# Attention values with the probabilities as the loaded operand, cross scores eight heads at a time, and a scheduler with other step costs

## The chip, the cores and the metric

The kernel runs on one core of one Trainium2 chip, as one launch. The metric is the device time of that core in microseconds (us). The core has four compute engines that run their own instruction streams and meet only at semaphores: TensorE (PE), VectorE (DVE), ScalarE (ACT) and GpSimd (POOL); SyncE (SP) only issues DMAs here.

## The reference

One decoder block on `x` (64 sequences of 256 tokens, 256 features) and a context (64 x 120 x 256), all float32, 16 heads of 16 features:

1. `x += local_attention(layernorm(x))`: each token sees the 7 tokens around it.
2. `x += cross_attention(layernorm(x), ctx)`: softmax of q·k/4 over 120 context keys, then the values.
3. `y = layernorm(x); y += causal_attention(rmsnorm(y))`: 256 x 256 scores per head, upper triangle masked.
4. `x += y + moe(rmsnorm(y))`: a 256 to 1024 to 256 network with silu, times the sum of the normalised top-2 gate weights.

For heads h and queries q the part that is touched by the change is `out[q,h,:] = sum_k exp(s[k,q,h]) v[k,h,:] / sum_k exp(s[k,q,h])` of steps 2 and 3.

## The kernel before, in words

The 64 sequences go through five lanes (`LANES`), each with its own SBUF tiles. `sequence_parts` lists the steps of one sequence: name, engine, a cost in us, a lag, what it follows, what it takes (`single`: one of four PSUM banks; `quad`: the other four banks together; `prob`: one of three probability buffers). `Plan` plays these costs through once, on the host, for all 64 sequences, and so fixes the order of the steps on each engine; older sequences go first, by `SENIORITY` us per sequence. At run time every engine walks its list in that order and waits on semaphores; the costs have no other effect than the order and the buffers.

In a cross or causal layer a sequence goes through: `project` q, k, v; `max` (scores queries-first, for the row maxima; DVE reduces them); `round_max`, `shift`; then for each group g of four heads `scores` (L678 and L683: keys-first scores, on four 32-row parts of the array at once, plus the shift by the maxima; ACT writes exp of them to `prob`, L839; POOL masks the causal ones, L967), and `values`. `values` (L699) loads V as the stationary operand, 32 columns (16 features, a column of ones for the row sum, padding) into each of four 32-column parts of the array, and streams the probabilities of four heads, 256 queries wide, so its result is features-first. ACT copies it to `rest` (L844); when the four groups are done, `untangle` (L710) transposes it back, eight 128x128 transposes per layer, and DVE divides by the row sums (L1081, L1082). `turn_out` (L724) and `project_out` (L733) follow.

A float32 matmul appears in the trace as two LDWEIGHTS and two MATMUL records, a transpose or a bfloat16 matmul as one of each. The whole array and its 32-row or 32-column parts are used in turn by the steps that PE goes through. The gate of step 4 (`gate`, L742) is the one place where a 128x128 float32 operand is loaded to have only a few columns (8) streamed against it.

Steps on PE are issued in the order of `plan.order["PE"]`; a step's semaphore wait holds all that stands behind it.

Of the kernel before, what the change touches and what calls it, by code (L numbers as in the profile page):

```python
# [7 lines left out]
P = 128  # L8
LANES = 5
HD = 16  # L10
# [8 lines left out]
SLOT = 32  # L19
VW = HD + 1  # L20
PROBS = 3
# [43 lines left out]
SENIORITY = 30.0  # L65


def sequence_parts(T, C):
# [12 lines left out]
    loaded = part("load", (), "SP", 2 * DMA_ISSUE, [], [("lane", ())], lag=2.6)  # L81
    done = loaded
    for layer in (LOCAL, CROSS, CAUSAL):
        a = part("moments", (layer,), "DVE", 1.03, [done])
        a = part("moments", (layer,), "POOL", 3.13 if layer == CAUSAL else 1.6, [a])
        normed = part("norm", (layer,), "ACT", 2.03 if layer == CAUSAL else 1.09, [a])
        added = [part("norm", (layer,), "POOL", 1.41, [normed])] if layer < CAUSAL else []
        turned = through("turn", (layer,), 0.44, "ACT", 0.59, [normed])
        if layer == LOCAL:
            rows, sent, fetched, before = {}, {}, {}, []  # L90
            for w in "kvq":
                pe = part("project_rows", (w,), "PE", 1.73, [turned, *before], [("single", ("project_rows", (w,)))])
                before = [pe]
                rows[w] = part("project_rows", (w,), "DVE", 0.69, [pe], (), [("single", ("project_rows", (w,)))])
                if w != "q":
                    sent[w] = part("send", (w,), "SP", DMA_ISSUE, [rows[w]], lag=2.0)
            for w in "kv":
                fetched[w] = part("fetch", (w,), "SP", DMA_ISSUE, [sent[w]], [(w + "_window", ())], lag=4.5)
            ready, reduced = [rows["q"], fetched["k"]], []
            for c, (w, b, first, n) in enumerate(CHUNKS):  # L100
                if c == DOTS:
                    a = part("window_max", (), "DVE", 1.39, reduced[-1:])
                    a = part("window_exp", (), "ACT", 0.39, [a])
                    ready = [part("window_sum", (), "DVE", 1.34, [a]), fetched["v"]]
                pool = {("k", 3): 1.82, ("k", 2): 1.28, ("v", 6): 2.52, ("v", 5): 2.15}[w, n]
                dve = {("k", 3): 0.95, ("k", 2): 0.68, ("v", 6): 0.85, ("v", 5): 0.735}[w, n]
# [7 lines left out]
        else:  # L114
            source = turned
            if layer == CROSS:
                source = through("turn_ctx", (), 0.23, "ACT", 0.36, [loaded])
            operands = [through("project", (layer, "q"), 1.73, "ACT", 1.68 if layer == CROSS else 1.18, [turned]),
                        through("project", (layer, "k"), 0.87 if layer == CROSS else 1.73, "ACT", 0.61, [source])]
            valued = through("project", (layer, "v"), 0.87 if layer == CROSS else 1.73, "DVE",  # L120
                             0.42 if layer == CROSS else 0.74, [source])
            last = []
            for f, (tb, ms, keys) in enumerate(max_fills(layer, T, C)):
                pe = 1.2 if layer == CROSS else 2.0 if tb == 0 else 1.4
                step = ("max", (layer, f))
                a = part(*step, "PE", pe, operands, [("quad", step)])
                last = [part(*step, "DVE", 2.05 if layer == CROSS else 2.2, [a, *last], (), [("quad", step)])]
            a = part("round_max", (layer,), "DVE", 0.61, last)
            shifted = through("shift", (layer,), 0.12, "DVE", 0.27, [a])
            drained, weighted = [], []  # L130
            for g in range(4):
                step = ("scores", (layer, g))
                a = part(*step, "PE", 0.65 if layer == CROSS else 1.0, [shifted],
                         [("quad", step), ("prob", (layer, g))])
                a = part(*step, "ACT", 1.03 if layer == CROSS else 1.5, [a], (), [("quad", step)])
                if layer == CAUSAL:
                    a = part(*step, "POOL", 1.2, [a])
                step = ("values", (layer, g))
# [4 lines left out]
            attended = None  # L143
            for tb in range(2):
                attended = through("untangle", (layer, tb), 0.44, "DVE", 0.7, drained,
                                   also=[attended] if attended else [])
        a = through("turn_out", (layer,), 0.44, "ACT", 0.66 if layer == LOCAL else 0.59, [attended])
        done = through("project_out", (layer,), 1.73, "DVE", 0.69, [a], also=added)
    a = part("moments", (3,), "DVE", 1.03, [done])
    a = part("moments", (3,), "POOL", 1.57, [a])  # L150
    normed = part("norm", (3,), "ACT", 0.9, [a])
    added = part("norm", (3,), "POOL", 1.27, [done])
    turned = through("turn", (3,), 0.44, "ACT", 0.59, [normed])
    gated = ("gate", (), "PE")
    a = through("gate", (), 0.8, "DVE", 0.64, [turned])
    a = part("gate", (), "ACT", 1.24, [a])
    weighed = part("weigh", (), "DVE", 0.95, [a])
    ups = []
    for m in range(4):
        pe = part("up", (m,), "PE", 1.73, [turned] + ([gated] if m > 1 else []), [("single", ("up", (m,)))])  # L160
        a = part("up", (m,), "ACT", 0.6, [pe] + ups[-2:-1])
        ups.append(part("up", (m,), "DVE", 0.69, [a] + ups[-1:], (), [("single", ("up", (m,)))]))
    done = through("down", (), 6.91, "DVE", 0.87, ups[-1:], also=[weighed, added])
# [26 lines left out]
class Plan:  # L190
# [3 lines left out]
    def __init__(self, N, T, C):  # L194
# [12 lines left out]
        last = {}  # L207
        missing = {(n, i): len(p.after) for n in range(N) for i, p in enumerate(parts)}
# [11 lines left out]
        while True:  # L220
            for e in engines:
                if e not in idle:
                    continue
                for entry in ready[e]:
                    _, n, i = entry
                    p = parts[i]
                    if all(free[kind] for kind, _ in p.takes):
# [8 lines left out]
                        events.setdefault(round(now + p.busy, 4), []).append(("free", n, i))  # L236
                        events.setdefault(round(now + p.busy + p.lag, 4), []).append(("seen", n, i))
# [34 lines left out]
def decoder(nc, t, out):  # L272
# [8 lines left out]
    with ExitStack() as ctx:  # L281
# [44 lines left out]
        acc = [rest[s][:].rearrange("p a b t -> p (a b) t") for s in range(LANES)]  # L326
# [206 lines left out]
        with nc.Block(no_gpsimd_drain=True) as block:  # L533
# [45 lines left out]
            def _(pe):  # L579
# [7 lines left out]
                for name, seq, args in plan.order["PE"]:  # L587
# [81 lines left out]
                    elif name == "scores":  # L669
                        L, g = args  # L670
                        m, e = divmod(g, 2)
# [3 lines left out]
                        for n, (key0, keys, q0, qs, col) in enumerate(key_blocks(L, T, C)):  # L675
                            for r in range(4):
                                rows = slice(32 * r, 32 * r + 32)
                                nc.tensor.matmul(ps[0:keys, first + r, col:col + qs], kT[s][rows, m, key0:key0 + keys],  # L678
                                                 qT[s][e][rows, m, q0:q0 + qs], start=(n == 0), stop=False,
                                                 tile_position=(32 * r, 0), skip_group_check=True)  # L680
                            for r in range(4):
                                rows = slice(32 * r, 32 * r + 32)
                                last = nc.tensor.matmul(ps[0:keys, first + r, col:col + qs], pick[rows, g, 0:keys],  # L683
                                                        nmaxT[s][rows, q0:q0 + qs], start=False, stop=True,
                                                        tile_position=(32 * r, 0), skip_group_check=True)
                        last.then_inc(filled[b], 1)
                    elif name == "values":
                        L, g = args
                        blocks = key_blocks(L, T, C)
                        wait_taken(pe, "project", seq, L, "v")  # L690
                        if L == CAUSAL:
                            pe.wait_ge(masked[s], reached["masked", "scores", seq, (L, g)])
                        else:
                            wait_taken(pe, "scores", seq, L, g)
                        b = bank(name, seq, args)
                        pr = prob_of(seq, L, g)
# [473 lines left out]
```

## Time and profile before

| | |
|---|---|
| median of 3 runs | 4562.63 us (4554.41 to 4563.38) |
| the profiled execution | 4559.31 us, its span 4557.6 us |
| PE MATMUL records | 37952, busy 4115.0 us (90%) |
| DVE, ACT, POOL busy | 2720.4, 1881.6, 2401.0 us |
| mean granted TensorE clock | 0.954 of full |

"Busy" is the union of an engine's records; those of PE overlap, as a matmul's record covers its way through the array. How long a step holds PE is therefore read as the time from its first record's start to the next step's first start, not as the sum of durations. The granted clock has two levels, 1.0 (2.4 GHz) and 0.5 (1.2 GHz).

### The profile page before, as it was taken

How to read it: one execution, taken by the hardware profiler on the slowest of the kernel's cores; microseconds unless marked ns; L12 is line 12 of the kernel's file. 1: busy time of each engine (PE TensorE's matmuls, PEld its weight loads, DVE VectorE, ACT ScalarE, POOL GpSimd, SP SyncE). 2: the span in 40 equal slices, each digit the busy share in tenths (PEclk: the TensorE clock that was granted, in tenths of full speed). 3: DMA queues.
4: the chain of work that ended last, by engine and by line, in shares of the span. 5: the costliest groups of instructions: out<-in, count | busy, mean ns of one | idle time of the engine just before them, and what ended most of it. 6: DMA issues, size and time to landing. Idle time of an engine off the chain costs nothing.

```text
span 4557.6 us, 92958 instructions
## 1 busy us (share of the span) xinstructions
PE 4115.0 (90%) x37952; PEld 3118.6 (68%) x38016; DVE 2720.4 (60%) x5137; ACT 1881.6 (41%) x3649; POOL 2401.0 (53%) x2898
## 2 busy tenths in 40 slices
PE   4799999999999999989989999999999998999987
PEld 4577766667677667667667677766676776676665
DVE  4657556556566566566565575565565665665642
ACT  1344443443443444444435334434444434444442
POOL 4655455555555555555555554555554555555511
PEclk8799999999999999999999999999999999999998
DMA  4110111111111111111111101111111111111000
GB/s 140 47 59 31 55 55 41 54 38 51 59 36 55 56 36 53 59 36 53 59 36 53 59 30 51 58 43 54 37 52 59 36 53 59 36 53 59 32 6 6
DMA packets 87129, 221.29 MB, mean 49 GB/s; under 512 B 8316, under 2 KB 53688, under 8 KB 70328
## 3 DMA queue, kind: packets, MB, share of 16 engines
q1 hardware_dynamic: 86712, 215.34, 13.8%
q8 instruction: 310, 5.08, 0.5%
q14 instruction: 107, 0.88, 0.1%
HBM read 164.92 MB, written 50.39 MB: 47 GB/s over the span
## 4 chain that ended last, share of the span: by engine, by line
PE 73%; DVE 12%; ACT 5%; DMA 5%; issue 2%; POOL 2%; SPq 0%; DVEq 0%; POOLq 0%
PE ps L761 10%; PE ps L630 9%; PE ps L678 8%; PE ps L614 7%; PE ps L733 7%; PE ps L699 7%; PE ps L649 5%; PE ps L752 5%; PE ps L636 4%; DVE nmax L1064 3%; DMA y<-in_ctx 3%; PE ps L596 2%; PE ps L710 2%; DMA out<-x 2%; PE ps L656 2%
## 5 line engine op out<-in xcount | busy, mean ns | idle before, releaser
L956 POOL TENSOR_TENSOR chunks<-v_windows,xT 128x560 f32<-128x560 f32 (+1 forms) x384 | 859.9, 2268 | 410.0 <-DVE xT L1041 286.6
L839 ACT ACTIVATE prob<-ps 120x1024 f32<-120x1024 f32 (+1 forms) x512 | 633.4, 1237 | 978.8 <-PE ps L683 973.0
L1064 DVE TENSOR_REDUCE nmax<-ps 128x16 f32<-128x1920 f32 (+2 forms) x320 | 713.8, 2231 | 108.3 <-PE ps L656 67.5
L951 POOL TENSOR_TENSOR chunks<-rest,k_windows 128x512 f32<-128x512 f32 (+1 forms) x384 | 551.2, 1453 | 223.6 <-issue 70.4
L678 PE MATMUL ps<-held 32*120 32x256 f32 (+2 forms) x6144 | 479.7, 394 | 107.9 <-DVE nmax L1064 69.5
L761 PE MATMUL ps<-w_down,held 128*128 128x256 f32 x2048 | 495.7, 404 | 75.8 <-DVE held L1109 75.8
L967 POOL TENSOR_SCALAR_AFFINE_SELECT prob<-prob 128x512 f32<-128x512 f32 x512 | 312.9, 636 | 406.8 <-ACT prob L839 406.4
L761 PEld LDWEIGHTS ps<-w_down,held 128*128 128x128 f32 x2048 | 412.1, 203 | 152.4 <-DVE held L1109 88.8
L752 PE MATMUL ps<-xT,w_up 128*128 128x256 f32 x2048 | 472.6, 384 | 12.1 <-ACT xT L802 12.1
L678 PEld LDWEIGHTS ps<-held 32*120 32x120 f32 (+1 forms) x6144 | 255.0, 191 | 276.2 <-issue 230.9
L752 PEld LDWEIGHTS ps<-xT,w_up 128*128 128x128 f32 x2048 | 382.3, 191 | 66.5 <-ACT xT L802 18.2
L649 PE MATMUL ps<-held 32*128 32x128 f32 (+2 forms) x8192 | 374.4, 314 | 46.2 <-DVE nmax L1064 27.9
L699 PE MATMUL ps<-prob,va 120*32 120x256 f32 (+2 forms) x6144 | 398.6, 364 | 2.2 <-issue 2.0
L649 PEld LDWEIGHTS ps<-held 32*128 32x128 f32 x8192 | 285.3, 187 | 138.7 <-issue 111.4
L902 POOL TENSOR_SCALAR ms<-mv 128x2 f32<-128x2 f32 x192 | 41.8, 218 | 629.0 <-DVE mv L1002 622.2
L1021 DVE TENSOR_REDUCE xT<-chunks 128x32 f32<-128x512 f32 (+1 forms) x384 | 291.4, 766 | 127.5 <-POOL chunks L951 127.3
L1021 DVE TENSOR_REDUCE held<-chunks 128x80 f32<-128x560 f32 (+1 forms) x384 | 291.0, 767 | 126.7 <-POOL chunks L956 126.2
L844 ACT COPY rest<-ps 128x256 f32<-128x256 f32 x512 | 188.9, 371 | 198.5 <-PE ps L699 197.5
L699 PEld LDWEIGHTS ps<-prob,va 120*32 120x32 f32 (+1 forms) x6144 | 150.0, 110 | 171.4 <-issue 119.3
L881 ACT ACTIVATE rest<-ps 128x512 f32<-128x512 f32 x256 | 151.9, 593 | 276.0 <-PE ps L752 212.6
L802 ACT COPY xT<-ps 128x512 f32<-128x512 f32 x256 | 148.3, 591 | 220.8 <-PE ps L596 220.8
L1093 DVE TENSOR_TENSOR x<-x,ps 128x512 f32<-128x512 f32 x128 | 87.9, 687 | 251.3 <-PE ps L733 250.6
(139 smaller groups left out, 7039.1 us busy)
## 6 DMA issues: line engine op xcount, KB each, us to landing
k_windows<-passed_k SPq DMA_DIRECT2D x64, 1024.0 KB, 5.1
v_windows<-passed_v SPq DMA_DIRECT2D x64, 1024.0 KB, 4.9
x<-in_x SPq DMA_DIRECT2D x64, 256.0 KB, 2.9
passed_k<-rest SPq DMA_DIRECT2D x64, 256.0 KB, 2.0
passed_v<-held SPq DMA_DIRECT2D x64, 256.0 KB, 4.0
out<-x SPq DMA_DIRECT2D x64, 256.0 KB, 2.2
y<-in_ctx SPq DMA_DIRECT2D x64, 120.0 KB, 2.7
w_up<-in_up SPq DMA_DIRECT2D x1, 1024.0 KB
```

The source lines that it names most:

```text
L614: last = nc.tensor.matmul(ps[:, b, tb * D:(tb + 1) * D], tokens, W[f"local_{w}"][:, k, :], start=(k == 0), stop=(k == 1))
L630: last = nc.tensor.matmul(ps[:, b, m * n:(m + 1) * n], wt[:, k, m * P:(m + 1) * P], src[:, k, 0:n], start=(k == 0), stop=(k == 1))
L649: last = nc.tensor.matmul(ps[:, first + r, place * keys:(place + 1) * keys], qT[s][e][rows, m, tb * P:(tb + 1) * P], kT[s][rows, m, 0:keys ...
L678: nc.tensor.matmul(ps[0:keys, first + r, col:col + qs], kT[s][rows, m, key0:key0 + keys], qT[s][e][rows, m, q0:q0 + qs], start=(n == 0), s ...
L699: last = nc.tensor.matmul(ps[SLOT * j:SLOT * (j + 1), b, q0:q0 + qs], va[s][0:keys, kb, VW * (4 * g + j):VW * (4 * g + j) + SLOT], pr[0:ke ...
L752: last = nc.tensor.matmul(ps[:, b, m * T:(m + 1) * T], w_up[:, k, (2 * m2 + m) * P:(2 * m2 + m + 1) * P], xT[s][:, k, :], start=(k == 0), ...
L761: last = nc.tensor.matmul(ps[:, b, tb * D:(tb + 1) * D], hid[s][:, m, tb * P:(tb + 1) * P], w_down[:, m, :], start=(m == 0), stop=(m == F ...
L839: nc.scalar.activation(dst[0:keys], ps[0:keys, first:first + 4, 0:dst.shape[2]], ACT.Exp, scale=SCALE).then_inc(emptied[b], 1)
L951: last = nc.gpsimd.tensor_tensor(chunk_of(c).rearrange("p (j d) -> p j d", d=D), q_row, window("k", (b + first) * D, (D, n), (1, D)), ALU. ...
L956: last = nc.gpsimd.tensor_tensor(chunk_of(c).rearrange("p (h i j) -> p h i j", i=HD, j=WINDOW), window("v", b * D + first * HD, (HD, n), ( ...
L1021: nc.vector.tensor_reduce(to, chunk_of(c).rearrange("p (x i) -> p x i", i=width), AX_X, ALU.add).then_inc(reduced[s], 1)
L1064: nc.vector.tensor_reduce(dst, src, AX_X, ALU.max, negate=True).then_inc(emptied[b], 1)
```

## The change

- `values` is one step per half m of the heads (eight heads) and no longer one per four. The probabilities [keys x 128 queries] of one head are the loaded operand and V with its ones column, 17 columns, is streamed. The result is queries-first, for two blocks of 128 queries and eight heads in one bank. The array isn't divided. A cross half has 16 such matmuls, a causal half 24 (two key blocks for the second query block).
- ACT's copy to `rest` and `untangle` go; DVE divides straight from the bank of `values`, 8 heads and both query blocks at a time.
- Cross `scores` fills the quad with two groups (eight heads) before ACT's two exps and takes two `prob` buffers; causal scores stay at four heads. `PROBS` is 4.
- The planner has other costs and lags, `SENIORITY` 22, and adds 0.3 us where PE goes over to a divided step (`max`, `scores`) and 0.2 us where it comes back.

```diff
-PROBS = 3
+PROBS = 4
+def score_units(layer):
+    return [(0, 1), (2, 3)] if layer == CROSS else [(0,), (1,), (2,), (3,)]
-LAG = {"PE": 0.21, "ACT": 0.05, "DVE": 0.05, "POOL": 0.05}
+LAG = {"PE": 0.21, "ACT": 0.15, "DVE": 0.15, "POOL": 0.1}
+DIVIDED = {"max": "rows", "scores": "rows"}
+DIVIDE, REJOIN = 0.3, 0.2
-SENIORITY = 30.0
+SENIORITY = 22.0
...
-                a = part(*step, "PE", 0.44 if layer == CROSS else 0.65, [a, valued, *weighted],
-                         [("single", step)], [("prob", (layer, g))])
+                a = part(*step, "PE", 1.71 if layer == CROSS else 2.57, [*ready, valued, *weighted],
+                         [("single", step)], [("prob", (layer, g)) for g in (2 * m, 2 * m + 1)])
-                drained = [part(*step, "ACT", 0.37, [a, *drained], (), [("single", step)])]
+                drained = [part(*step, "DVE", 0.6, [a, *drained], (), [("single", step)])]
...
@@ TensorE @@
-                        for kb, (key0, keys, q0, qs, col) in enumerate(blocks):
...
                             for j in range(4):
-                                last = nc.tensor.matmul(ps[SLOT * j:SLOT * (j + 1), b, q0:q0 + qs],
-                                                        va[s][0:keys, kb, VW * (4 * g + j):VW * (4 * g + j) + SLOT],
-                                                        pr[0:keys, j, col:col + qs],
-                                                        start=(kb == 0), stop=(kb == len(blocks) - 1),
-                                                        tile_position=(0, SLOT * j), skip_group_check=True)
-                        last.then_inc(filled[b], 1)
-                    elif name == "untangle":
...
-                        for g in range(4):
-                            last = nc.tensor.transpose(ps[:, b, g * P:(g + 1) * P],
-                                                       acc[s][:, g, tb * P:(tb + 1) * P], ident[:])
+                                for tb in range(2):
+                                    seen = [k for k in blocks if k[2] <= tb * P]
+                                    for kb, (key0, keys, q0, qs, col) in enumerate(seen):
+                                        own = col + tb * P - q0
+                                        last = nc.tensor.matmul(to[:, tb, 4 * e + j, :], pr[0:keys, j, own:own + P],
+                                                                va_heads[s][0:keys, kb, 4 * g + j, :],
+                                                                start=(e == 0 and j == 0 and tb == 0 and kb == 0),
+                                                                stop=(kb == len(seen) - 1), skip_group_check=True)
...
@@ ScalarE @@
-                    elif name == "values":
...
-                        nc.scalar.copy(acc[s][:, g, :],
-                                       ps[:, b, 0:T]).then_inc(emptied[b], 1)
...
@@ VectorE @@
+                    elif name == "values":
...
+                        v = ps[:, b, 0:2 * 8 * VW].rearrange("p (t h i) -> p t h i", t=2, i=VW)
+                        inverse = rsum[s][:, :, 8 * m:8 * m + 8]
+                        settle(nc.vector.reciprocal(inverse, v[:, :, :, HD]))
+                        nc.vector.tensor_tensor(o[s].rearrange("p b (h i) -> p b h i", i=HD)[:, :, 8 * m:8 * m + 8, :],
+                                                v[:, :, :, 0:HD], inverse.unsqueeze(3).to_broadcast([P, 2, 8, HD]),
                                                 ALU.mult).then_inc(emptied[b], 1)
```

## Rows read from the trace of the kernel before

**Rows 1.** The page: busy time by engine, the chain, and the granted clock.
```profile
PE 4115.0 (90%) x37952; PEld 3118.6 (68%) x38016; DVE 2720.4 (60%) x5137; ACT 1881.6 (41%) x3649; POOL 2401.0 (53%) x2898
...
PE 73%; DVE 12%; ACT 5%; DMA 5%; issue 2%; POOL 2%; SPq 0%; DVEq 0%; POOLq 0%
...
core 0: 4557.6 us, clock 0.954
```

**Rows 2.** Busy time by stretch: length, PE, PEld, DVE, ACT, POOL, granted clock, DMA.
```profile
1000.00:2000.00 1000.00, 922.99 (x8660) 699.27 (x8676) 609.56 (x1140) 425.54 (x821) 539.23 (x652) 0.96 0.14 48
3000.00:4000.00 1000.00, 922.15 (x8662) 695.77 (x8680) 611.18 (x1136) 428.17 (x825) 537.36 (x652) 0.96 0.14 48
```

**Rows 3.** Tile x: min/median/max ns, first and last start (two per sequence).
```profile
L1125 DVE SCALAR_TENSOR_TENSOR x<-ps,fac,x x128: 473/476/486, 246.0 to 4553.0; 128x256 f32<-128x256 f32 x128
```

**Rows 4.** Order of time on PE: start, length, line, records (values, untangle, scores).
```profile
2000.35 0.86 PE L699 MATMUL ps<-prob,va 128*32 128x256 f32 x16
2001.14 2.00 PE L614 MATMUL ps<-w_local_v,xT 128*128 128x256 f32 x8
2002.98 1.04 PE L710 MATMUL ps<-ident,rest 128*128 128x128 f32 x8
2003.95 0.71 PE L678 MATMUL ps<-held 32*120 32x256 f32 x8
...
2004.69 0.64 PE L699 MATMUL ps<-prob,va 120*32 120x256 f32 x8
2005.26 2.00 PE L614 MATMUL ps<-w_local_q,xT 128*128 128x256 f32 x8
...
2010.64 1.89 PE L630 MATMUL ps<-xT,w_causal_q 128*128 128x256 f32 x8
2012.37 1.89 PE L630 MATMUL ps<-xT,w_causal_k 128*128 128x256 f32 x8
```

**Rows 5.** Order of time on PE: the gate and the step behind it.
```profile
2024.07 0.95 PE L742 MATMUL ps<-w_gate,xT 128*128 128x8 f32 x8
2024.88 5.43 PE L752 MATMUL ps<-xT,w_up 128*128 128x256 f32 x24
```

**Rows 6.** The same: cross k, at clock 0.5 (first two), at 1.0 (last two).
```profile
1290.41 2.06 PE L630 MATMUL ps<-y,w_cross_k 128*128 128x120 f32 x8 [0.23 <-ACT y L806]
1292.27 1.06 PE L724 MATMUL ps<-ident,held 128*128 128x128 f32 x4
...
2051.44 1.15 PE L630 MATMUL ps<-y,w_cross_k 128*128 128x120 f32 x8 [0.33 <-ACT y L806]
2052.43 0.60 PE L724 MATMUL ps<-ident,held 128*128 128x128 f32 x4
```

**Rows 7.** Groups of instructions: busy us, mean ns, idle before.
```profile
L844 ACT COPY rest<-ps 128x256 f32<-128x256 f32 x512 | 188.9, 371 | 198.5 <-PE ps L699 197.5
L1082 DVE TENSOR_TENSOR held<-ps,rsum 128x256 f32<-128x256 f32 x256 | 108.7, 425 | 8.8
L1081 DVE RECIPROCAL rsum<-ps 128x16 f32<-128x16 f32 x256 | 64.0, 250 | 147.9 <-PE ps L710 147.4
```

**Rows 8.** Busy time by stretch, columns as in Rows 2.
```profile
2032.10:2035.50 3.40, 0.39 (x8) 0.00 (x0) 3.30 (x8) 0.86 (x2) 0.82 (x2) 1.00 0.00 0
2035.50:2038.90 3.40, 3.39 (x8) 2.77 (x9) 3.40 (x3) 0.00 (x0) 2.06 (x2) 0.51 0.00 0
...
1284.60:1288.00 3.40, 1.76 (x38) 1.36 (x36) 3.26 (x8) 0.00 (x0) 0.00 (x0) 1.00 0.50 151
1288.00:1291.40 3.40, 1.86 (x8) 1.55 (x9) 1.61 (x3) 0.36 (x1) 0.00 (x0) 0.51 0.11 37
1291.40:1294.90 3.50, 3.50 (x14) 2.69 (x12) 2.70 (x6) 1.20 (x3) 1.12 (x3) 0.50 0.00 0
...
1615.70:1619.10 3.40, 1.54 (x7) 1.39 (x8) 3.40 (x4) 0.54 (x1) 2.12 (x1) 1.00 0.00 0
1619.10:1622.50 3.40, 3.40 (x18) 2.99 (x17) 1.89 (x3) 0.00 (x0) 0.00 (x0) 1.00 0.00 0
```

More of the change, by code:

```diff
@@ L130, in sequence_parts @@
+            shifted = through("shift", (layer,), 0.12, "DVE", 0.18, [a])
             drained, weighted = [], []
-            for g in range(4):
[L132 to L138, printed above, removed]
-                a = part(*step, "PE", 0.44 if layer == CROSS else 0.65, [a, valued, *weighted],
-                         [("single", step)], [("prob", (layer, g))])
-                weighted = [a]
-                drained = [part(*step, "ACT", 0.37, [a, *drained], (), [("single", step)])]
@@ L143, in sequence_parts @@
[L143 to L150, printed above, removed]
@@ L151, in sequence_parts @@
-    normed = part("norm", (3,), "ACT", 0.9, [a])
-    added = part("norm", (3,), "POOL", 1.27, [done])
-    turned = through("turn", (3,), 0.44, "ACT", 0.59, [normed])
+            for m in range(2):
+                ready = []
+                for u, gs in enumerate(score_units(layer)):
+                    if gs[0] // 2 != m:
+                        continue
+                    step = ("scores", (layer, u))
+                    a = part(*step, "PE", 1.1 if layer == CROSS else 0.82, [shifted],
+                             [("quad", step)] + [("prob", (layer, g)) for g in gs])
+                    a = part(*step, "ACT", 1.9 if layer == CROSS else 1.36, [a], (), [("quad", step)])
+                    if layer == CAUSAL:
+                        a = part(*step, "POOL", 1.2, [a])
+                    ready.append(a)
+                step = ("values", (layer, m))
+                a = part(*step, "PE", 1.71 if layer == CROSS else 2.57, [*ready, valued, *weighted],
+                         [("single", step)], [("prob", (layer, g)) for g in (2 * m, 2 * m + 1)])
+                weighted = [a]
+                drained = [part(*step, "DVE", 0.6, [a, *drained], (), [("single", step)])]
@@ L154, in sequence_parts @@
+            attended = drained[0]
+        a = through("turn_out", (layer,), 0.44, "ACT", 0.57 if layer == LOCAL else 0.49, [attended])
+        done = through("project_out", (layer,), 1.73, "DVE", 0.6, [a], also=added)
+    a = part("moments", (3,), "DVE", 0.94, [done])
+    a = part("moments", (3,), "POOL", 1.53, [a])
+    normed = part("norm", (3,), "ACT", 0.82, [a])
+    added = part("norm", (3,), "POOL", 1.23, [done])
+    turned = through("turn", (3,), 0.44, "ACT", 0.49, [normed])
     gated = ("gate", (), "PE")
-    a = through("gate", (), 0.8, "DVE", 0.64, [turned])
@@ L156, in sequence_parts @@
-    a = part("gate", (), "ACT", 1.24, [a])
-    weighed = part("weigh", (), "DVE", 0.95, [a])
+    a = through("gate", (), 0.95, "DVE", 0.55, [turned])
+    a = part("gate", (), "ACT", 1.13, [a])
+    weighed = part("weigh", (), "DVE", 0.9, [a])
     ups = []
@@ L226, in __init__ @@
                     p = parts[i]
-                    if all(free[kind] for kind, _ in p.takes):
+                    if all(len(free[kind]) >= k for kind, k in Counter(kind for kind, _ in p.takes).items()):
                         ready[e].remove(entry)
@@ L674, in _ @@
                         first = SINGLES + 4 * (b - SINGLES)
[L675 to L685, printed above, removed]
+                        for n, g in enumerate(score_units(L)[u]):
+                            m, e = divmod(g, 2)
+                            for key0, keys, q0, qs, col in key_blocks(L, T, C):
+                                for r in range(4):
+                                    rows = slice(32 * r, 32 * r + 32)
+                                    nc.tensor.matmul(ps[0:keys, first + r, n * T + col:n * T + col + qs],
+                                                     kT[s][rows, m, key0:key0 + keys], qT[s][e][rows, m, q0:q0 + qs],
+                                                     start=(n == 0 and col == 0), stop=False,
+                                                     tile_position=(32 * r, 0), skip_group_check=True)
@@ new lines, in _ @@
+                        for n, g in enumerate(score_units(L)[u]):
+                            for key0, keys, q0, qs, col in key_blocks(L, T, C):
+                                for r in range(4):
+                                    rows = slice(32 * r, 32 * r + 32)
+                                    last = nc.tensor.matmul(ps[0:keys, first + r, n * T + col:n * T + col + qs],
+                                                            pick[rows, g, 0:keys], nmaxT[s][rows, q0:q0 + qs],
+                                                            start=False, stop=True, tile_position=(32 * r, 0),
+                                                            skip_group_check=True)
```

125 lines of the change are left out of this document (64 added, 61 removed).

## The prediction, made before the changed kernel was run

> **What bounds the kernel now.** I read the page first, then busy time by stretch, then the order of time on PE. The page gives PE 90% busy and 73% of the chain that ended last; no other engine is above 60% [rows 1]. In the steady part PE is busy 922 to 923 us of every 1000 [rows 2], so it idles 7.7%. A sequence leaves every (4553.0 - 246.0)/63 = 68.4 us [rows 3]; of these PE is idle 5.3. Hence what the change adds to or takes from the time for which PE is held counts nearly in full, 64 times, and work on ACT, DVE or POOL counts only where PE ends up waiting for it. The order of time shows how long a step holds PE (start to next start). The mean granted clock of 0.954 [rows 1] means that (1 - 0.954) x 2 = 9% of the span, some 6 us per sequence, ran at 1.2 GHz.
>
> **What goes from PE.** A cross `values` of four heads holds PE 2005.26 - 2004.69 = 0.57 us; 2000.35 to 2001.14 is 0.79 for x16 records, which is the causal form [rows 4]. Four of each per sequence: 4 x 0.57 + 4 x 0.79 = 5.44. The eight records of `untangle` hold 2003.95 - 2002.98 = 0.97 with the step over to the divided array behind them, which `scores` would pay anyway; at the 0.11 of one transpose it is 0.87, twice per sequence 1.74. Together 7.18 us per sequence go.
>
> **What comes.** Per sequence 2 x 16 cross and 2 x 24 causal matmuls = 80, each with its own 128-column float32 operand, so 160 pairs of records. The trace has one step of this form, the gate: eight records hold PE 2024.88 - 2024.07 = 0.81 us [rows 5], though only 8 columns are streamed. A record at 256 columns takes 0.216 ((2012.37 - 2010.64)/8 [rows 4]), so by its columns alone a record of 8 would need 0.216 x 8/256 = 0.007; the operand's load sets the pace. 0.81/8 is 0.101, but the first load hides behind the step before. Cross k, 120 columns, takes (2052.43 - 2051.44)/8 = 0.124 with its head, and again 0.23 at the lower clock ((1292.27 - 1290.41)/8 [rows 6]), so the load slows with the clock. In a run of 32 or 48 records I take 0.111 each, between these. A cross half then holds PE 3.55 us, a causal half 5.33; per sequence 160 x 0.111 = 17.8. Bounds: 0.101 gives 16.2, 0.124 gives 19.8. The costs written in the planner, 1.71 and 2.57, are half of mine; no row has a load that short for 128 float32 columns.
>
> **Cross scores.** A group holds PE 2004.69 - 2003.95 = 0.74 [rows 4]. Eight records of 256 columns on four parts at once are 8/4 x 0.216 = 0.43; four bfloat16 records, one pass each at half of that, are 0.11; the other 0.2 is going over. A unit of two groups is then 0.74 + 0.54 = 1.28, two units 2.56 for 2.96: -0.4. Coming back costs as well: the full step behind `values` holds 2002.98 - 2001.14 = 1.84 [rows 4], where eight records at 0.216 are 1.73: 0.1 more. Ten divided steps go (eight `values`, two `scores`), several of them neighbours of others; I take -1.0 (0 to -1.5).
>
> **Beside PE.** ACT loses 512 copies of 371 ns (2.95 us per sequence), DVE swaps its 256 reciprocals and 256 products for as many of the same size [rows 7], SP, POOL and the DMAs keep their work. All of this lies beside PE, at 41 to 60% of the span: 0. If the cover went, ACT's copies could be seen only as PE's waits, and these are inside the 5.3 us. The `values` steps wait for both groups' exps (and masks), and behind them stands all of PE; with four `prob` buffers and older sequences first this should cost no more than now; 0 to +1 us. The quad is held for two exps. Slower PE lets others get ahead, and the new costs and lags describe waits better: of 5.3 us idle I take back 2 (bounds 5 back, 1 more).
>
> **Sum on PE at an unchanged clock:** -7.18 + 17.8 - 0.4 - 1.0 - 2 = +7.2 us per sequence, x 64 = +460: 4559 + 460 = about 5020. The profiled execution stands 3 us under the median of the runs shown.
>
> **The clock.** The clock fell behind 2032.1 to 2035.5, where PE was busy 0.39 of 3.4 us. It also fell behind 1284.6 to 1288.0, busy 1.76 us with 38 records, nearly all on 32-row parts, and stayed up behind 1615.7 to 1619.1, busy only 1.54 us but with 256-column records on the whole array [rows 8]. So it isn't the time with a record in flight that keeps it up; the columns that stream explain these three better. In the new `values` 17 columns stream per 0.111 us, which take 0.216 x 17/256 = 0.014, for 3.55 or 5.33 us on end; the steps of before stream nearly throughout. I take it that PE counts as idle there and the clock falls in or behind each of the four steps. A low stretch is 3.4 us (2035.5 to 2038.9) or 6.9 us (1288.0 to 1294.9), and half of it is lost: 1.7 to 3.4. I take 2.8, nearer the longer, because a sparse step that is itself caught at 0.5 (loads double, rows 6) cannot bring the clock back: 4 x 2.8 = 11.2 us per sequence, +717. Forecast: 5020 + 717 = 5737, say 5740. Its own range: 4 x 1.7 gives 5455; 4 x 3.4 with no idle recovered gives 6018, so 5450 to 6000. Mean clock: some 22 us plus what is left of today's 6 in about 87, 0.84 to 0.88.
>
> The Trainium skill speaks against my clock term. "TensorE: Matmul & The Clock Gate" (section on HAM oscillation, and the table under "Why this matters for your kernels") has the clock fall after idle gaps between bursts of matmuls; here loads and matmuls follow without a gap, so by it the clock holds and the sum is the 5020 of the first rival. The 1284.6 stretch has gaps as well as records, so the trace doesn't refute the page.
>
> The skill's page "TensorEngine Tiling (Array Packing)" ("When to Use Tiling") speaks against the change itself: for a narrow streamed operand it advises to swap it into the stationary place and tile by columns, which is the kernel before. The trace agrees so far: the old form holds PE 7.2 us per sequence with its untangling, the gate's form would hold it 17.8.
>
> **Rivals.**
> (A) The clock stays as it is. For it: the loads follow each other without a gap, and no row shows a long stretch of loads alone, so what the clock makes of one is open. Against it: the 1284.6 stretch [rows 8]. Time: 5020, from 4850 (0.101 per record, all idle recovered) to 5150.
> (B) A load under a 17-column stream takes half of what the gate shows, 0.056 a record, as the planner's 1.71/32 and 2.57/48 say; PE's sum becomes -7.18 + 9.0 - 1.4 - 2 = -1.6 us per sequence, -102: 4457, faster. The point from which it decides: 7.18 + 1.4 + 2 = 10.6 us for 160 records, 0.066 each. For it: only the costs in the diff. Against it: rows 5 and both pairs of rows 6, where a load of this size never came faster than 0.101.
> (C) The planner's order goes wrong. It believes that `values` holds PE half as long as it does, so DVE and ACT have orders made for earlier results. As PE is the late one everywhere, the others wait and PE doesn't; at most PE's idle stays at 5.3 us (+128 on any case), which the ranges hold. Not counted as a case.
>
> **Chances.** Forecast 0.57, A 0.29, B 0.10, 0.04 for other ways. The predicted time is that of the likeliest, 5740. The range reaches from A's low end to just under the forecast's own high end: 4850 to 5950; outside are B and the tails. A measurement of this kernel tells about 0.2% from no change. Faster 0.08, same 0.02 (B or the rest near break-even), slower 0.90.
>
> **What would show it.** L699 and L710 are gone; the new `values` has 10240 MATMUL records with 17 columns. Starts 0.111 us apart at clock 1.0 and 0.21 to 0.23 at 0.5 prove the load as the pace; 0.056 would be B. A cross half should hold PE 3.5, a causal one 5.3 us. Clock: for the forecast the granted clock reads 0.5 in stretches that begin within or behind the `values` steps, mean under 0.9; for A it stays at 0.95 or above with the span near 5020. PE idle under 5 us per sequence, ACT at some 1690 us busy, cross scores unit 1.3 us. A span within 1% of before would refute the count of loads, the base of every figure here.

## The result, and the profile after

The changed kernel takes 5633.2 us (median of 4 runs, 5575.29 to 5655.81) where the kernel before takes 4561.2: a ratio of 1.2334 (95% interval 1.2239 to 1.2429). The profiled execution took 5641.62 us, its span is 5639.9. Slower was forecast, at 5740 us.

The page of the changed kernel, busy time by engine, and the mean clock of its core:

```profile
PE 5379.1 (95%) x41088; PEld 4582.1 (81%) x41088; DVE 2746.5 (49%) x5137; ACT 1716.2 (30%) x3137; POOL 2401.4 (43%) x2898
...
PE ps L730 25%; PE ps L647 8%; PE ps L631 8%; PE ps L666 7%; PE ps L696 7%; POOL chunks L977 5%; PE ps L783 4%; PE ps L755 4%; PE ps L774 4%; PE ps L613 3%; PE ps L653 3%; PE ps L673 2%; DVE nmax L1085 2%; DVE held L1131 1%; PE ps L746 1%
...
core 0: 5639.9 us, clock 0.844
```

PE is fuller than before (95% for 90% in [rows 1]). DVE, ACT and POOL have smaller shares, as their work is nearly the same or less in a longer span (ACT's copies are gone: 1716 for 1882 us). A quarter of the chain is one line, L730, the new `values`. The clock fell from 0.954 to 0.844, so (1 - 0.844) x 2 = 31% of the span ran at 1.2 GHz.

Steady stretch (columns as in Rows 2) and the last step on tile x:

```profile
1000.00:2000.00 1000.00, 970.44 (x7384) 825.96 (x7386) 500.48 (x927) 307.66 (x567) 434.35 (x520) 0.84 0.12 39
...
L1147 DVE SCALAR_TENSOR_TENSOR x<-ps,fac,x x128: 473/477/486, 300.4 to 5635.3; 128x256 f32<-128x256 f32 x128
```

A sequence leaves every (5635.3 - 300.4)/63 = 84.7 us, where it was 68.4 [rows 3]: +16.3. PE idles 3.0% of it, 2.5 us, where it was 5.3.

The new `values` on PE, in order of time (causal x48, cross x32 records), with the steps behind:

```profile
2532.43 0.94 PE L696 MATMUL ps<-held 32*128 32x256 f32 x16
2533.18 0.34 PE L704 MATMUL ps<-nmaxT,pick 32*128 32x256 bf16 x8
2533.45 7.00 PE L730 MATMUL ps<-va,prob 128*128 128x17 f32 x48
2540.38 1.66 PE L696 MATMUL ps<-held 32*128 32x256 f32 x16
...
2549.66 6.22 PE L730 MATMUL ps<-va,prob 128*128 128x17 f32 x48
2555.72 3.76 PE L631 MATMUL ps<-w_local_k,xT 128*128 128x256 f32 x8
2559.27 2.82 PE L647 MATMUL ps<-xT,w_causal_k 128*128 128x256 f32 x8
2561.93 1.89 PE L631 MATMUL ps<-w_local_v,xT 128*128 128x256 f32 x8
...
2574.73 3.67 PE L730 MATMUL ps<-va,prob 120*128 120x17 f32 x32
2578.24 1.10 PE L613 MATMUL ps<-ident,held 128*128 128x128 f32 x4
```

The cross half holds PE 2578.24 - 2574.73 = 3.51 us, 0.110 per record: the load's pace, as in the gate's row [rows 5]. The causal ones hold 6.93 and 6.06, not 48 x 0.111 = 5.33. The rest is in the clock. Busy time by stretch around them:

```profile
2529.90:2533.40 3.50, 3.50 (x37) 2.79 (x35) 1.60 (x3) 0.00 (x0) 3.48 (x2) 1.00 0.00 0
2533.40:2536.90 3.50, 3.50 (x39) 3.45 (x31) 0.74 (x2) 1.45 (x1) 1.22 (x2) 1.00 0.24 80
2536.90:2540.40 3.50, 3.50 (x22) 3.46 (x21) 0.00 (x0) 0.00 (x0) 0.00 (x0) 0.55 0.33 110
2540.40:2543.90 3.50, 3.50 (x33) 3.00 (x33) 1.59 (x6) 1.49 (x2) 1.35 (x4) 0.50 0.00 0
...
2553.10:2556.50 3.40, 3.40 (x21) 3.31 (x21) 0.55 (x2) 0.00 (x0) 0.00 (x0) 0.68 0.00 0
2556.50:2559.90 3.40, 3.40 (x9) 2.68 (x9) 0.52 (x2) 0.00 (x0) 0.00 (x0) 0.50 0.00 0
```

In 2533.4 to 2536.9 PE is busy all the time, PEld too (3.45 of 3.50 us), and still the clock falls behind it. In 2536.9 to 2540.4, at 0.55, only 17 records of the step start, where 3.5/0.111 = 31 would (the x22 counts also records under way at the edges and the next step's). From start to start it is 0.112 us at the upper clock and 0.213 us at the lower one, the medians over all `values` steps of this execution: the float32 loads slow down with the clock. The dense step that follows pays as well: eight records of 256 columns take 2559.27 - 2555.72 = 3.55 us, twice their 1.73.

### The profile page after: what moved, and what is told of

Its sections match the earlier page's. It is cut to its first block, busy times and chain, and to the rows that moved or that the text cites. A ratio compares the mean times of both kernels' runs of the same rounds, so it can differ in the third digit from the quotient of the medians.

```text
span 5639.9 us, 98075 instructions
## 1 busy us (share of the span) xinstructions
PE 5379.1 (95%) x41088; PEld 4582.1 (81%) x41088; DVE 2746.5 (49%) x5137; ACT 1716.2 (30%) x3137; POOL 2401.4 (43%) x2898
## 3 DMA queue, kind: packets, MB, share of 16 engines
q8 instruction: 332, 5.44, 0.4%
## 4 chain that ended last, share of the span: by engine, by line
PE 78%; DVE 10%; POOL 8%; issue 3%; ACT 1%; DMA 0%; DVEq 0%; SPq 0%; POOLq 0%
PE ps L730 25%; PE ps L647 8%; PE ps L631 8%; PE ps L666 7%; PE ps L696 7%; POOL chunks L977 5%; PE ps L783 4%; PE ps L755 4%; PE ps L774 4%; PE ps L613 3%; PE ps L653 3%; PE ps L673 2%; DVE nmax L1085 2%; DVE held L1131 1%; PE ps L746 1%
## 5 line engine op out<-in xcount | busy, mean ns | idle before, releaser
L730 PEld LDWEIGHTS ps<-va,prob 128*128 128x128 f32 (+1 forms) x10240 | 1416.3, 225 | 61.4 <-issue 51.0
L730 PE MATMUL ps<-va,prob 128*128 128x17 f32 (+1 forms) x10240 | 1424.0, 289 | 33.3 <-POOL prob L988 33.3
L774 PE MATMUL ps<-xT,w_up 128*128 128x256 f32 x2048 | 562.3, 423 | 14.5 <-DVE held L1131 12.3
L696 PE MATMUL ps<-held 32*120 32x256 f32 (+2 forms) x6144 | 470.6, 429 | 104.3 <-DVE nmaxT L1097 89.9
L696 PEld LDWEIGHTS ps<-held 32*120 32x120 f32 (+1 forms) x6144 | 330.4, 220 | 237.8 <-DVE nmaxT L1097 114.4
L1103 DVE RECIPROCAL rsum<-ps 128x16 f32<-128x16 f32 x256 | 65.6, 256 | 826.6 <-PE ps L730 826.2
L666 PE MATMUL ps<-held 32*128 32x256 f32 (+2 forms) x8192 | 449.3, 357 | 11.6 <-DVE nmax L1085 5.6
L666 PEld LDWEIGHTS ps<-held 32*128 32x128 f32 x8192 | 335.1, 216 | 128.1 <-issue 104.6
L950 POOL TENSOR_TENSOR x<-x,y 128x512 f32<-128x512 f32 x64 | 81.2, 1268 | 736.7 <-DVE y L1115 736.7
L844 ACT COPY held<-ps 128x512 f32<-128x512 f32 x64 | 37.4, 585 | 831.3 <-PE ps L647 831.3
L1131 DVE SCALAR_TENSOR_TENSOR held<-rest,ps 128x512 f32<-128x512 f32 x256 | 173.9, 679 | 216.3 <-ACT rest L902 215.9
```

The costliest lines, as they stand in the source:

```text
L666: last = nc.tensor.matmul(ps[:, first + r, place * keys:(place + 1) * keys], qT[s][e][rows, m, tb * P:(tb + 1) * P], kT[s][rows, m, 0:keys ...
L696: nc.tensor.matmul(ps[0:keys, first + r, n * T + col:n * T + col + qs], kT[s][rows, m, key0:key0 + keys], qT[s][e][rows, m, q0:q0 + qs], s ...
L730: last = nc.tensor.matmul(to[:, tb, 4 * e + j, :], pr[0:keys, j, own:own + P], va_heads[s][0:keys, kb, 4 * g + j, :], start=(e == 0 and j ...
L774: last = nc.tensor.matmul(ps[:, b, m * T:(m + 1) * T], w_up[:, k, (2 * m2 + m) * P:(2 * m2 + m + 1) * P], xT[s][:, k, :], start=(k == 0), ...
```

## The experiments

**More columns behind the same loads (six times, three times, two heads' worth).** Each `values` matmul streams its 17 columns six (or three) times over, to the right of its own place, where the next heads write over them. (V padded by 85 columns, so that the real neighbours are streamed, does not fit into SBUF; that kernel has no time.)

```diff
-                                        last = nc.tensor.matmul(to[:, tb, 4 * e + j, :], pr[0:keys, j, own:own + P],
-                                                                va_heads[s][0:keys, kb, 4 * g + j, :],
-                                                                start=(e == 0 and j == 0 and tb == 0 and kb == 0),
+                                        c0 = VW * (4 * e + j)
+                                        v = va_heads[s][0:keys, kb, 4 * g + j, :]
+                                        last = nc.tensor.matmul(to[:, tb, c0:c0 + TIMES * VW],
+                                                                pr[0:keys, j, own:own + P],
+                                                                v.unsqueeze(1).to_broadcast([keys, TIMES, VW]),
+                                                                start=(kb == 0),
```

> The changed kernel, with every values matmul streaming its head's 17 columns of V six times over (102 columns; the five copies to the right of a head's own place are overwritten by the next heads). The loads are the same 160 pairs per sequence; 102 columns take 2 x 102 / (2 x 2400) us per record = 0.0425 to 0.085 us, under the 0.112 from start to start. Theory (sparse columns let the clock fall): starts stay 0.112 apart at the upper clock, the mean clock goes from 0.844 to 0.95 or more, the time from 5633 to 4900 to 5000 us. Rival 1 (the clock falls because of PE's waits or the loads themselves): 0.84 and 5630. Rival 2 (the clock costs little, the loads are all of it): near 5600 even with the clock up.

> The same with three times 17 = 51 columns. Theory: between 34 columns (5519 us, clock 0.861) and 102: clock 0.87 to 0.94, 5050 to 5400. Rival 1: 5520 to 5630.

A third kernel streams 34 columns, the head's own and the next head's, and starts each head's sum in the same way as the other two. The kernels with 34 and 51 columns have two runs each:

> The same with 34 columns streamed. Theory: 34 columns are still sparse beside a load (0.028 of 0.112 us); the clock stays low in most values steps, mean 0.84 to 0.88, 5450 to 5640. If any wider stream would do, whatever its width, it would be near the 102-column kernel, under 5050. Rival 1: 5630 and 0.84.

| columns streamed per load | time, us | mean clock |
|---|---|---|
| 17 (the change) | 5633 | 0.844 |
| 34 | 5519 | 0.861 |
| 51 | 5146 | 0.931 |
| 102 | 4896 (ratio to before 1.0736, 1.0719 to 1.0754) | 0.984 |

TensorE does six times the streaming, with the same loads, the same order and the same buffers, and the kernel is 737 us faster. The order of time of the kernel with 102 columns: a causal half, a cross unit of scores (L697, L705), a cross half:

```profile
2520.01 5.60 PE L733 MATMUL ps<-va,prob 128*128 128x102 f32 x48
2525.45 1.92 PE L632 MATMUL ps<-w_local_k,xT 128*128 128x256 f32 x8
2527.20 1.89 PE L648 MATMUL ps<-xT,w_causal_k 128*128 128x256 f32 x8
...
2534.81 1.14 PE L697 MATMUL ps<-held 32*120 32x256 f32 x16
2535.78 0.40 PE L705 MATMUL ps<-nmaxT,pick 32*120 32x256 bf16 x8
2536.10 1.99 PE L759 MATMUL ps<-w_local_o,xT 128*128 128x256 f32 x8
...
2541.73 3.71 PE L733 MATMUL ps<-va,prob 120*128 120x102 f32 x32
2545.28 0.60 PE L614 MATMUL ps<-ident,held 128*128 128x128 f32 x4
```

The causal half holds PE 5.44 us and the cross half 3.55: the pace of the loads is nearly unchanged (0.113 and 0.111). What vanished is the low clock in and behind the steps. In the changed kernel it lies inside 85 of the 128 cross steps and 115 of the 128 causal ones, with 102 columns inside 3 and 2. Rival 1 of the expectation (PE's waits, or the loads as such, lower the clock) falls: the loads are the same, and so are PE's largest waits (90.6 us for `nmaxT` and 33.0 for `prob`, before 89.9 and 33.3). Rival 2 falls with the 737 us. More columns behind a load also send more results to PSUM; these kernels don't separate the two.

**The planner told the true length of `values`.**

```diff
-                a = part(*step, "PE", 1.71 if layer == CROSS else 2.57, [*ready, valued, *weighted],
+                a = part(*step, "PE", 3.55 if layer == CROSS else 5.33, [*ready, valued, *weighted],
```

> The changed kernel with the planner's costs of values on PE set to what a step holds at the upper clock, 3.55 (cross) and 5.33 us (causal), in place of 1.71 and 2.57. Theory: PE is busy 97% of the steady part already, so another order can give back little: 5560 to 5680. Rival (the order made for values of half the length is part of the loss): under 5520.

5383.0 us (5377.4 to 5388.2), 250 under the change. My theory missed; the rival is right. Busy time in the same stretch, the change first, then this kernel:

```profile
1000.00:4000.00 3000.00, 2913.39 (x22250) 2479.92 (x22248) 1485.95 (x2751) 931.91 (x1706) 1306.19 (x1565) 0.84 0.12 39
```

```profile
1000.00:4000.00 3000.00, 2994.28 (x23506) 2611.03 (x23542) 1621.84 (x2906) 964.43 (x1802) 1378.69 (x1651) 0.85 0.12 41
```

PE's idle goes from 87 to 6 us in 3000, 2.7% of 5633 or some 150 us. The other 100 are about 60 us of low clock and 40 us of PE's steps, by the split at the end of this section. The largest wait of PE in the steady work of the changed kernel, in the line below, is 0.4 us here:

```profile
PE ps L696 <- DVE nmaxT L1097: 89.9, 58, 2.8
```

I read this so: a planner that believes a step half as long as it is puts `scores` too early into PE's list, and all behind it stands. The wait and the 250 us are shown, this reading of them is not. It is the wait that the forecast had dismissed as its case C.

**Both together.** The two edits above in one kernel.

> The changed kernel with both: the 17 columns streamed six times over, and the planner's costs of values at 3.55 and 5.33 us. Alone these gave 4896 us (from 5633) and 5383 us. Theory (two separate losses, one of the clock, one of PE's waits, 110 us of gaps in 3000): the waits go again, 4700 to 4800 us at clock 0.98. Rival (the right costs help only by keeping values steps apart, which the clock fix already does): 4850 to 4900.

4720.8 us (4705.8 to 4725.0), ratio 1.0354 (1.0330 to 1.0378), clock 0.989: the theory was right. The true costs give 175 us on top of the clock's 737, less than the 250 they gave alone, and 912 of the 1072 us are undone by the two. What is left over the kernel before, 160 us, is not the price of the loads. By the split below PE's own steps are 621 us longer, and less idle and less low clock hide 456 of them.

**The values part undone, the rest kept.** The old `values`, ACT copy and `untangle` in the changed kernel; `values` at 0.5 and 0.72 us in the planner.

```diff
-                step = ("values", (layer, m))
-                a = part(*step, "PE", 1.71 if layer == CROSS else 2.57, [*ready, valued, *weighted],
-                         [("single", step)], [("prob", (layer, g)) for g in (2 * m, 2 * m + 1)])
+                    step = ("values", (layer, g))
+                    a = part(*step, "PE", 0.5 if layer == CROSS else 0.72, [ready, valued, *weighted],
+                             [("single", step)], [("prob", (layer, g))])
```

> The changed kernel with the values part undone: V loaded on 32-column parts, probabilities streamed 256 wide, ACT's copy and the transposes back; kept are cross scores by eight heads, four prob buffers and the new planner costs, lags and seniority (values at 0.5 and 0.72 us, copy 0.28). Theory: 0.4 to 0.5 us per sequence less for cross scores and up to 3 us of PE's idle recovered: 4350 to 4510, clock 0.95 to 0.98. Rival (the planner's new costs also lose): 4560 to 4800.

4433.3 us, ratio 0.9735 (0.9719 to 0.9751): the time is as the theory had it, its parts are not. By the split below PE's idle gave 36 us where up to 3 us per sequence (192) were thought possible, and the low clock, for which the theory had no term, gave 82. Then cross scores of four heads as well:

```diff
-    return [(0, 1), (2, 3)] if layer == CROSS else [(0,), (1,), (2,), (3,)]
+    return [(0,), (1,), (2,), (3,)]
```

> The kernel with the old values part and cross scores of four heads again (planner cost 0.55 and 0.95 us per group): left of the change are the planner's other costs and lags, seniority 22, the 0.3/0.2 us for dividing, and four prob buffers. The kernel with the old values part and scores of eight took 4433 us, before 4555. Theory: eight heads at a time are worth 0.4 to 0.8 us per sequence (26 to 50 us), the new order the rest: 4455 to 4500. Rival (the gain is all from eight heads at a time): 4545 or more. Rival (it is all order): 4433.

4321.6 us, ratio 0.9474 (0.9459 to 0.9490). None of the three expectations: eight heads at a time don't gain here, they lose 112 us, though a unit holds PE as short as computed. PE's longest wait, kernel with eight heads, then the one with four:

```profile
PE ps L774 <- DVE x L1119: 194.9, 59, 3.6
```

```profile
PE ps L683 <- DVE nmax_parts L1099: 99.7, 31, 5.7
```

With eight, `up` waits once per sequence, 3.3 us, for the bank of a `project_out` that DVE adds late (L1119). The order of time shows why it is late:

```profile
2528.77 2.12 POOL L982 TENSOR_TENSOR chunks<-v_windows,xT 128x560 f32<-128x560 f32 x1 [1.92 <-DVE held L1047]
2529.08 1.83 DVE L1129 TENSOR_SCALAR ntop<-top 128x2 f32<-128x2 f32 x1
...
2531.63 2.48 POOL L982 TENSOR_TENSOR chunks<-v_windows,xT 128x672 f32<-128x672 f32 x1 [0.74 <-DVE held L1047]
...
2532.41 1.71 DVE L1143 TENSOR_TENSOR fac<-tsum,fac_r 128x2 f32<-128x2 f32 x1
...
2534.76 0.69 DVE L1119 TENSOR_TENSOR x<-x,ps 128x512 f32<-128x512 f32 x1
...
2535.59 2.73 PE L774 MATMUL ps<-xT,w_up 128*128 128x256 f32 x8 [3.30 <-DVE x L1119]
```

Two DVE instructions on 128x2 elements take 1.83 and 1.71 us, where the shortest of their lines take 0.17 and 0.16. Of the 128 executions of these two lines 119 are longer than 1 us. Each of the 119 lies beside a POOL instruction of L982 and ends with it (median difference 0.02 us), and none of the nine short ones does. With four heads at a time only 32 of the 128 are that long. The excess, some 3.2 us per sequence, is about as long as PE's wait. So in this order small work of DVE falls beside long work of POOL, and PE pays for it; no run moved the two apart to prove it. Whether eight heads make that order or whether any other change of the plan might have, these runs don't say; see the bfloat16 pair below, where it is the other way round.

**Four prob buffers alone**, in the kernel before (`PROBS = 4`).

> The kernel before with four prob buffers in place of three, all else unchanged. It tells whether the 239 us between the kernel before (4561) and the one with the old values part and cross scores of four heads (4322) come from the buffer or from the planner's costs, lags and seniority. Theory (the costs): 4530 to 4580. Rival (the buffer): under 4400.

4558.7 us, ratio 1.0002 (0.9989 to 1.0014): nothing. The fourth buffer alone brings nothing in the old order, so the 239 us from 4561 to 4322 need the planner's costs, lags, seniority and the 0.3/0.2 us for dividing. Which of these it is, and whether the new order would do as well with three buffers, was not tried.

**The same loads in bfloat16.** `prob` and V in bfloat16, nothing else changed.

```diff
-        prob = [sb(f"prob{n}", [P, 4 * (T + P)]) for n in range(PROBS)]
+        prob = [sb(f"prob{n}", [P, 4 * (T + P)], BF16) for n in range(PROBS)]
-        va = per_lane("va", [P, 2, VPAD])
+        va = per_lane("va", [P, 2, VPAD], BF16)
```

> The changed kernel with prob and V in bfloat16 (the exps are written, and V is copied, in bfloat16): one record of a 128-column bfloat16 operand per matmul, 80 per sequence in place of 160. Theory (the float32 load is the price): starts 0.03 to 0.06 us apart, values hold PE 2.4 to 4.8 us per sequence in place of 17.8, steps are short, so the clock is 0.93 or more: 4150 to 4350. Rival (a pair of records costs 0.11 whatever is loaded): 8.9 us per sequence, 4450 to 4650.

4266.6 us, ratio 0.9366 (0.9337 to 0.9395), clock 0.962. On PE:

```profile
2522.62 0.75 PE L730 MATMUL ps<-va,prob 128*128 128x17 bf16 x24 [1.03 <-POOL prob L988]
2523.30 0.94 PE L696 MATMUL ps<-held 32*128 32x256 f32 x16
...
2548.56 0.56 PE L730 MATMUL ps<-va,prob 120*128 120x17 bf16 x16
2548.98 1.13 PE L647 MATMUL ps<-y,w_cross_k 128*128 128x120 f32 x8
```

A cross half now holds PE 0.42 us (3.51 in float32), a causal one 0.68 (5.44 with 102 columns): 0.026 to 0.028 per pair, and half the pairs. The theory was right in time, clock and cause, and its price of a load too cautious: 2.2 us per sequence where it had 2.4 to 4.8. PE now idles 550 us, 13% of the span. The Trainium skill ("TensorE: Matmul & The Clock Gate", on weight-path perf modes) says that the fast weight load works for 128 weights of a type other than float32; the rows fit that, 0.028 for 0.111 us, but no run here shows that this mode is what makes the difference.

**Cross scores of four heads in the bfloat16 kernel**, once with the planner's `values` at 0.42 and 0.63 us, once at the change's 1.71 and 2.57:

> The kernel with prob and V in bfloat16 and the new values form (4267 us), with cross scores of four heads again and the planner's costs of values at what bfloat16 holds (0.42 and 0.63 us). Theory (eight heads at a time cost about 110 us with the old values part, 4433 for 4322): 4080 to 4200. Rival (that loss belonged to that order alone): 4230 to 4300.

> The bfloat16 kernel with the new values form (4267 us) with cross scores of four heads, and the costs of values left at 1.71 and 2.57 us. The run that also took these costs to 0.42 and 0.63 gave 4493 us, a loss of 226. This one tells which of its two edits lost. If the true, short costs did (they let the planner lay steps so tightly that any lateness stalls PE): 4100 to 4270. If cross scores of four heads did: 4450 to 4550.

4492.5 and 4501.4 us. Both figures for the first of them, 4080 to 4200 and 4230 to 4300, missed; for the second 4450 to 4550, if four heads at a time are what loses, was right. The costs of `values` make no difference to the time, four heads at a time lose 226 to 235 us. With the old values part they gained 112. So neither is a property of the unit of scores; I put both down to what the planner's list becomes. By the split below the loss here is mainly low clock, 160 to 180 us more of it (mean clock 0.924 and 0.929 for 0.962), while the 112 us were PE's idle. What in the list decides stays open.

**The old values form in bfloat16**, cross scores of four heads, `values` at 0.3 and 0.4 us.

> The old values form with the new order and cross scores of four heads (4322 us), prob and V in bfloat16, costs of values 0.3 and 0.4 us. This tells what the form is worth where loads are cheap. Theory: values hold PE 0.3 and 0.4 us per group in place of 0.57 and 0.79, so 2 to 2.5 us per sequence: 4150 to 4230, and the form with probabilities as the loaded operand is the faster by 50 to 120 us. Rival (the type alone brings it, the form nothing): equal to bf16_four within 20 us.

A causal and a cross `values` step of four heads on PE, each with the step behind it:

```profile
2553.87 0.35 PE L721 MATMUL ps<-prob,va 128*32 128x256 bf16 x8
2554.15 2.00 PE L631 MATMUL ps<-w_local_q,xT 128*128 128x256 f32 x8
...
2573.29 0.29 PE L721 MATMUL ps<-prob,va 120*32 120x256 bf16 x4
2573.51 0.66 PE L613 MATMUL ps<-ident,held 128*128 128x128 f32 x4
```

4194.2 us, ratio 0.9209 (0.9189 to 0.9230), inside its range, and the fastest kernel of all here. It has the values form and the four heads at a time of before; the two tiles in bfloat16, the fourth buffer and the planner's numbers are new. The expectation that the new form would be the faster one failed, its best is 4267, and so did the rival (equal within 20 us to the new form with four heads, 4492). As their orders differ, these two don't price the form alone. On PE alone the new form is the cheaper one in bfloat16: it holds PE 2 x 0.42 + 2 x 0.68 = 2.2 us per sequence, the old one 4 x 0.22 + 4 x 0.28 + 1.74 for `untangle` = 3.7. By the split PE's steps are 194 us shorter with the new form, and 192 us more idle and 66 us more low clock take that back.

**Where the time of each kernel went.** An estimate from each profiled execution's page: PE's idle is the span less its busy time; the low clock is (1 - mean clock) x span, all of it booked as if PE were busy then; what is left is PE's steps at the upper clock.

| kernel | span, us | idle | low clock | PE's steps |
|---|---|---|---|---|
| before | 4558 | 443 | 210 | 3905 |
| the change | 5640 | 261 | 880 | 4499 |
| 102 columns | 4893 | 278 | 78 | 4538 |
| true costs of `values` | 5386 | 109 | 819 | 4459 |
| both | 4723 | 145 | 52 | 4526 |
| old form, eight heads | 4424 | 407 | 128 | 3888 |
| old form, four heads | 4320 | 284 | 112 | 3923 |
| bfloat16, eight heads | 4254 | 550 | 162 | 3542 |
| bfloat16, four heads, costs 0.42 and 0.63 | 4486 | 548 | 341 | 3598 |
| bfloat16, four heads, costs 1.71 and 2.57 | 4491 | 659 | 319 | 3513 |
| bfloat16, old form, four heads | 4191 | 358 | 96 | 3736 |

## Why the prediction was right

- *The load sets the pace, 0.111 us a record, 17.8 us per sequence at the upper clock.* Right: the 43 cross and 13 causal steps of the changed kernel that no low clock touches hold PE 3.49 and 5.28 us (medians; 3.55 and 5.33 forecast), and with 102 columns, where the clock holds, it is 3.55 and 5.44. The planner's 1.71 and 2.57 in the diff are half; the rival B that took them at their word falls.
- *What goes, -7.18.* Gone as counted: L699 and L710 have no successor; ACT has 512 instructions fewer.
- *Cross scores and steps over to divided parts, -1.4.* In the kernel with 102 columns the cross unit holds PE from 2534.81 to 2536.10, 1.29 us (1.28 forecast). The split has all of PE's own terms together: 4499 - 3905 = 594 us or 9.3 per sequence, where -7.18 + 17.8 - 1.4 = 9.2 was forecast. What the -1.4 alone is worth in time could not be separated from the order in any run.
- *Idle, -2 of 5.3.* Measured -2.8. The number came out by luck. Case C held that the others wait and PE doesn't, and that a wrong cost is worth at most 128 us; with the true costs PE's idle vanishes in steady work and 250 us come back. Against this loss stands what the planner's other new numbers gain. The old form with eight heads at a time, the nearest kernel to the change, is 128 us faster than before, the one with four heads 239. How much of the two errors cancelled can't be told from kernels with different orders.
- *Unchanged clock: 5020.* The 102-column kernel gives 4896, but its clock is 0.984, above the 0.954 of before. The difference is worth some (0.984 - 0.954) x 4896 = 147 us, an estimate; at 0.954 it would stand near 5043. The split gives 4970 for the changed kernel with the low clock of before (5640 - 880 + 210). Both lie near 5020.
- *The clock, 4 x 2.8 = 11.2 us per sequence, 717 us.* The mechanism is shown: the clock falls in and behind the sparse steps, and 5633 - 4896 = 737 us (84.7 less (4888.8 - 279.9)/63 = 73.2, or 11.5 per sequence) go when they are dense. By the line above 147 of these are the low clock that the kernel before had already, so the term is rather 5633 - 5043 = 590 us or 2.3 per step. The split gives 880 - 210 = 670 us or 2.6. Both are inside the 1.7 to 3.4, where 2.8 was taken. I take it that the steps' low stretches replace some of the old ones, which I had added; no run shows that apart. "In or behind each of the four steps" holds for nearly all: in 240 of the 256 steps or within 4 us behind them the clock is low. The mean clock is 0.844 (0.84 to 0.88 forecast).
- *The forecast of 5740 against 5633* is 1.9% high. By the 102-column kernel this is +127 in the clock's term and -23 in PE's sum; by the split it is +47 in the clock's term and +54 in the idle's (-128 forecast, -182 measured). Which is nearer stays open.
- *The low end of rival A, 4850*, is a wrong sum: 0.101 per record takes 105 us off 5020 and the rest of the idle 211, which is some 4705. Nothing came of it, as the time lies far from there.

The tile row of the kernel with 102 columns on which 73.2 rests:

```profile
L1152 DVE SCALAR_TENSOR_TENSOR x<-ps,fac,x x128: 473/478/488, 279.9 to 4888.8; 128x256 f32<-128x256 f32 x128
```

The rule of the Trainium skill that the clock falls after idle gaps ("TensorE: Matmul & The Clock Gate", HAM oscillation) does not foresee this: at 2533.4 to 2536.9 there was no gap, PE was busy throughout and PEld for 3.45 of 3.50 us, and it fell. The advice of "TensorEngine Tiling (Array Packing)" ("When to Use Tiling"), to swap a narrow streamed operand into the loaded place and tile by columns, is borne out in float32: that is the form of the kernel before, and leaving it lengthened PE's steps by 594 us. In bfloat16 the fastest kernel has that form too, but there it holds PE longer, 3.7 for 2.2 us per sequence.

## What to carry to other kernels

Before swapping the operands of a matmul, find a row with the same loaded operand and a narrow stream, and price the step by start to next start: 128 float32 columns cost 0.10 to 0.12 us a record at the upper clock and 0.213 at the lower, two records a matmul, with 8 to 120 columns streamed behind them; with 256 columns the stream sets the pace, at 0.216. A long run of loads with little streaming costs a second time in the clock, although TensorE reads as fully busy; look at the granted clock by stretch, not at busy time. And where an order is computed from costs, a wrong cost is a change of its own: price it by a run with the true one, and don't judge a small edit by one order. Splitting the time into idle, low clock and steps shows which of the three it moved.

## What the runs showed that was not expected

- More streaming made the kernel faster: six times the columns, 737 us less.
- The planner's numbers alone are worth 239 us (5.2%), and one edit of them (`values` 1.71 to 3.55) 250 us.
- The sign of "eight heads at a time" turned with the rest of the plan: +112 us with the old values form in float32, -226 to -235 with the new one in bfloat16.
- DVE instructions on 128x2 elements took 1.7 to 1.9 us in place of 0.17, ending with a POOL instruction beside them, and PE waited behind them.
- In bfloat16 a pair of records with a 128-column load passes in 0.026 to 0.028 us, a quarter of the float32 pair, and a matmul needs one pair in place of two: 8 times less.
